# Three staged sender tiles in every four chunks, and a new order in chunk 0

### Which function is being tuned?

```python
# s, v: the 32 scalars and 32x3 vectors of a node
rhat = edge_vec / (norm(edge_vec) + 1e-12);  Y1 = sqrt(3) * rhat
emb  = exp(-0.5 * ((clip(r, 0, 1) - centers) * 7) ** 2) * sqrt(8) * (r <= 1)      # 8 per edge
w    = (silu(silu(emb @ w0 + b0) @ w1 + b1) @ w2 + b2).reshape(-1, 4, 32)          # weights of an edge
xs, xv = s @ W_up0 / sqrt(32), einsum("nmc,mk->nkc", v, W_up1) / sqrt(32)
ss, vv = xs[senders], xv[senders]                                                  # gather by sender
m0, m3 = w[:, 0] * ss, w[:, 3] * einsum("emc,ec->em", vv, Y1) / sqrt(3)
m1, m2 = w[:, 1, :, None] * ss[:, :, None] * Y1[:, None, :], w[:, 2, :, None] * vv
msg_s, msg_v = segment_sum([m0, m3], receivers), segment_sum([m1, m2], receivers)
out  = layernorm(x + project(msg_s, msg_v) / 16)
```

### What was edited?

Chunks are now taken in groups of four (QUAD). In a group the last tile of chunks 1, 2 and 3 is staged, in three buffers. SyncE fetches the first two buffers, 64 rows in each chunk, and ScalarE the third, 32 rows at the end of each chunk. Eight chunks instead of six (FIRST) take their senders from the columns made at the start. In chunk 0, VectorE makes the first half's messages ahead of chunk 1's edge columns. The third raw half is projected among chunk 0's work, through other PSUM banks, with ScalarE making the copies that VectorE made, where it was a block of its own ahead of chunk 1.

```diff
-SP_ROWS = 112
-ACT_ROWS = P - SP_ROWS
-SHARING = CHUNKS // 2 - 2
+QUAD = 4
+STAGES = QUAD - 1
+SHARING = CHUNKS // QUAD - 2
-FIRST = 6
+FIRST = 2 * QUAD
...
-        def in_stage(at):
-            return at is None or 1 <= at // 2 <= SHARING
-        def stages_next(at):
-            return at is None or at // 2 + 1 <= SHARING
+        def in_stage(at, j):
+            return j > 0 and (at is None or 1 <= at // QUAD <= SHARING)
+        def fills(at, ahead=1):
+            return at is None or 1 <= at // QUAD + ahead <= SHARING
...
         def _(sp):
+            def fetch(at, j, part):
+                i, half, ahead = ((1, 1, 0), (0, 0, 1), (0, 1, 1), (1, 0, 1))[j]
+                if fills(at, ahead):
+                    fetch_rows(sp, mybir.EngineType.SP, i, 64 * half + part.start, 64 * half + part.stop)
...
-                if b == 1 and stages_next(at):
-                    fetch(48, 80)
+                if j in (1, 3) and fills(at):
+                    sp.wait_ge(offsets_ready, STAGES * q + (j + 1) // 2)
+                    sp.sem_inc(turn_open, 1)
+                fetch(at, j, slice(0, 16))
                 if norms and from_chunk(at, LAG + 1) and has_next(at):
                     save_turn(c - LAG - 1, 1 - b)
-                if stages_next(at):
-                    if b == 0:
-                        sp.wait_ge(offsets_ready, k + 1)
-                        sp.sem_inc(turn_open, 1)
-                        fetch(0, 32)
-                    else:
-                        fetch(80, SP_ROWS)
+                fetch(at, j, slice(16, 32))
                 if has_next(at, 3):
                     load_rows(*after(k, b, 3), None if at is None else at + 3)
+                fetch(at, j, slice(32, 64))
                 if from_chunk(at, 1):
                     before, window = windows(c - 1, 2)
                     save_window(c - 1, before)
-                    if b == 0 and stages_next(at):
-                        fetch(32, 48)
                     sp.wait_ge(window_saved, 16 * c)
...
         def _(pool):
-                        if b == 1 and in_stage(at) and v == V - 1:
+                        if in_stage(at, j) and v == V - 1:
                             continue
...
         def _(pe):
+            def first_chunk(k, b):
+                third = list(raw_groups(2, 3))
+                def turned(i):
+                    transpose_edges(*third[i], to=win_ps)
+                def projected(i):
+                    g, _, _, v0, v1 = third[i]
+                    project_nodes(g, g % 2, [P] * (v1 - v0), to=upd_ps)
+                edge_weights(k, b, 0, 0, (0, 1))
+                turned(0)
+                edge_weights(k, b, 0, 0, (2, 3))
+                projected(0)
+                turned(1)
+                transpose_rows(0, 1, 1)
+                projected(1)
+                turned(2)
+                edge_weights(k, b, 0, 1, (0, 1))
+                projected(2)
+                turned(3)
+                hidden(0, 1, 1, 0)
+                projected(3)
+                for i in range(4):
+                    hidden(0, 1, 1, 1, (i,))
+                    if i == 0:
+                        pe.wait_ge(xT_copied, third[3][0] + 1)
+                    sum_messages(k, b, 0, 0, 4 * i, min(4 * i + 4, HALF_V))
+                edge_weights(k, b, 0, 1, (2, 3))
...
-                if at == 1:
-                    project_edges(raw_groups(2, 3))
+                if at == 0:
+                    first_chunk(k, b)
+                    return
...
         def _(act):
-                if b == 0 and in_stage(at):
-                    act.wait_ge(sp_gathered, 16 * SP_ROWS * k)
-                    act.wait_ge(act_gathered, 16 * ACT_ROWS * k)
-                    act.wait_ge(msg_ready, 4 * k)
-                    nc.scalar.activation(rows[1][1][:, HALF_V - 1, :], stage[:, :], ACT.Copy).then_inc(staged, 1)
-                if b == 0 and stages_next(at):
-                    act.wait_ge(senders_loaded, 16 * (k + 1))
-                    nc.scalar.activation(offset_list[0:1, :], sender_list[0:1, :], ACT.Copy, scale=float(ROW_BYTES))\
-                      .then_inc(offsets_ready, 1)
-                    act.wait_ge(offsets_ready, k + 1)
+                if j < STAGES:
+                    if in_stage(at, 1):
+                        act.wait_ge(fetched[j], 16 * P * q)
+                        act.wait_ge(msg_ready, 2 * c)
+                        nc.scalar.activation(rows[1 - b][1][:, HALF_V - 1, :], stage[j][:, :], ACT.Copy)\
+                          .then_inc(staged, 1)
+                    if fills(at):
+                        act.wait_ge(senders_loaded, 16 * STAGES * (q + 1))
+                        nc.scalar.activation(offset_list[j][0:1, :], sender_list[0:1, j, :], ACT.Copy,
+                                             scale=float(ROW_BYTES)).then_inc(offsets_ready, 1)
+                i = STAGES - 1
+                if j == i and fills(at):
+                    act.wait_ge(offsets_ready, STAGES * q + STAGES)
                     act.sem_inc(turn_open, 1)
-                    fetch_rows(act, mybir.EngineType.Activation, act_gathered, SP_ROWS, P)
+                if fills(at, 1 if j >= i else 0):
+                    first = 32 * ((j - i) % QUAD)
+                    fetch_rows(act, mybir.EngineType.Activation, i, first, first + 32)
...
         def _(dve):
-                if at == 1:
-                    for g, _, _, v0, v1 in raw_groups(2, 3):
-                        copy_xT(g, g % 2, n=(v1 - v0) * P)
+                if at == 0:
+                    messages(k, b, at, 0, q, j)
                 if has_next(at):
-                    edge_columns(*nxt, at_next)
+                    edge_columns(*nxt, at_next, q + (j + 1) // QUAD, (j + 1) % QUAD)
                 window_place(k, b, at)
-                messages(k, b, at, 0)
+                if at != 0:
+                    messages(k, b, at, 0, q, j)
```

More of the change, by code:

```diff
@@ L51 @@
 LAST_PARTS = (((0, 8, 1), (8, HALF_V, 2)), ((0, 8, 2), (8, 12, 2), (12, HALF_V, 2)))
-assert 2 * LAST_B <= 8 and CHUNKS % 2 == 0 and NODE_GROUPS % RING == 0 and LAG % 2 == 0
+assert 2 * LAST_B <= 8 and CHUNKS % QUAD == 0 and NODE_GROUPS % RING == 0 and LAG % QUAD == 0
 def spread(ap, axis, n):
@@ L148, in build @@
         idx = [sb(f"idx{b}", [P, V], I32) for b in range(2)]
-        sender_list = sb("sender_list", [1, P], I32)
-        offset_list = sb("offset_list", [1, P], I32)
+        sender_list = sb("sender_list", [1, STAGES, P], I32)
+        offset_list = [sb(f"offset_list{i}", [1, P], I32) for i in range(STAGES)]
         window_node = sb("window_node", [1, CHUNKS], I32)
-        stage = sb("stage", [P, FEAT])
+        stage = [sb(f"stage{i}", [P, FEAT]) for i in range(STAGES)]
         one_hot = [sb(f"one_hot{b}", [P, V, WINDOW]) for b in range(2)]
@@ L256, in build @@
         offsets_ready = sem("offsets_ready")
-        sp_gathered = sem("sp_gathered")
-        act_gathered = sem("act_gathered")
+        fetched = [sem(f"fetched{i}") for i in range(STAGES)]
         staged = sem("staged")
@@ L321, in each_chunk, with one, four @@
         def each_chunk(eng, body):
-            for c in range(FIRST):
[L326 to L336, removed]
+            def one(c, norms):
+                body(c // 2, c % 2, c, norms, c // QUAD, c % QUAD)
+            def four(q, norms):
+                for j in range(QUAD):
+                    body(2 * q + j // 2, j % 2, None, norms, q, j)
+            for c in range(FIRST):
+                one(c, False)
+            with eng.Fori(FIRST // QUAD, LAG // QUAD) as q:
+                four(q, False)
+            for c in range(LAG, LAG + QUAD):
+                one(c, True)
+            with eng.Fori(LAG // QUAD + 1, CHUNKS // QUAD - 2) as q:
+                four(q, True)
+            for c in range(CHUNKS - 2 * QUAD, CHUNKS):
+                one(c, True)
         def after(k, b, steps=1):
@@ new lines, in fills, with by_pool, fetch_rows @@
+        def fills(at, ahead=1):
+            return at is None or 1 <= at // QUAD + ahead <= SHARING
+        def by_pool(k, at, q, j, h):
+            if h == 0:
+                return 16 * HALF_V * k
+            if at is not None:
+                return 16 * sum(HALF_V - in_stage(c, c % QUAD) for c in range(j % 2, at, 2))
+            return 16 * (((2 * HALF_V - 2) * q + 2 if j % 2 else (2 * HALF_V - 1) * q + 1) + (HALF_V - j % 2) * (j // 2))
+        def fetch_rows(eng, engine, i, first, end):
+            for r in range(first, end, 16):
@@ L403, in fetch_rows @@
                 _, offsets = nc.values_load_multi_w_load_instructions(
-                    offset_list[0:1, j:j + 16], engines=[engine], min_val=0, max_val=(NODES - 1) * ROW_BYTES,
+                    offset_list[i][0:1, r:r + 16], engines=[engine], min_val=0, max_val=(NODES - 1) * ROW_BYTES,
                     skip_runtime_bounds_check_because="an edge's sender is a node")
-                for i, offset in enumerate(offsets):
```

(121 more changed lines are left out.)

### Where does the old version spend its time?

How to read it: one execution, slowest core, us unless ns; L and a number is a source line. 1 busy time by engine, 2 the same in 40 slices (tenths; PEclk the granted TensorE clock), 3 DMA queues, 4 the chain that set the end, 5 groups by cost and what they waited for, 6 DMA issues and landing times.

```text
span 3887.5 us, 71399 instructions
## 1 busy us (share of the span) xinstructions
PE 3174.8 (82%) x15646; PEld 2155.2 (55%) x15646; DVE 2668.5 (69%) x6635; ACT 1317.0 (34%) x2373; POOL 2900.8 (75%) x3088
## 2 busy tenths in 40 slices
PE   7888888888887878788888887888788888887887
PEld 6555555555555555555555555555555555555554
DVE  5777667666667667667666667667667666667666
ACT  4333333333333333333333333333333333333332
POOL 6777777777777777777777777777777777777775
PEclk9999888898888898888898888898888898888888
DMA  8222222222222222222222222222222222222221
GB/s 245 59 60 61 61 61 64 64 64 66 65 66 65 62 66 65 66 65 65 64 64 66 65 66 65 62 65 65 65 65 65 64 64 65 65 66 65 62 68 53
DMA packets 264842, 265.93 MB, mean 68 GB/s; under 512 B 117907, under 2 KB 215302, under 8 KB 264438
## 3 DMA queue, kind: packets, MB, share of 16 engines
q0 software_dynamic: 98272, 201.46, 20.2%
q1 hardware_dynamic: 151652, 55.20, 5.6%
q10 hardware_dynamic: 14642, 6.85, 0.6%
HBM read 241.41 MB, written 28.21 MB: 69 GB/s over the span
## 4 chain that ended last, share of the span: by engine, by line
POOL 69%; issue 24%; PE 3%; SPq 1%; DMA 1%; DVE 1%; POOLq 0%; ACT 0%; ACTq 0%; DVEq 0%
POOL rows L670 69%; SPq L407 1%; PE win_ps L826 1%; DMA x_ring<-in_x 1%; PE w_ps L717 1%; PE hid_ps L781 0%; PE w_ps L804 0%; PE hid_ps L785 0%; SPq L403 0%; PE hid_ps L708 0%; PE row_ps L741 0%; PE w_ps L800 0%; POOLq L332 0%; POOLq L658 0%; POOLq L660 0%
## 5 line engine op out<-in xcount | busy, mean ns | idle before, releaser
L670 POOL DMA_INDIRECT rows<-projected,idx x2905 | 2741.1, 944 | 891.1 <-issue 885.7
L1029 ACT ACTIVATE h<-hid_ps,bias 128x448 f32<-128x448 f32 x896 | 566.8, 633 | 1338.7 <-PE hid_ps L785 922.3
L804 PE MATMUL w_ps<-w_diag,h 128*128 128x256 f32 x3136 | 936.9, 423 | 0.0
L826 PE MATMUL win_ps<-msg,one_hot 128*64 128x256 f32 x6250 | 800.1, 388 | 0.0
L781 PE MATMUL hid_ps<-emb,w_groups 128*128 128x224 f32 x1792 | 555.1, 483 | 298.4 <-DVE emb L1261 293.9
L1331 DVE TENSOR_TENSOR dot<-rows,own_ps 128x1344 f32<-128x1344 f32 (+1 forms) x227 | 346.3, 1525 | 580.7 <-DMA rows<-projected,idx 580.6
L804 PEld LDWEIGHTS w_ps<-w_diag,h 128*128 128x128 f32 x3136 | 656.1, 216 | 146.5 <-issue 34.3
L781 PEld LDWEIGHTS hid_ps<-emb,w_groups 128*128 128x128 f32 x1792 | 468.1, 270 | 396.6 <-issue 313.9
L800 PE MATMUL w_ps<-b_rows,ones_bf 128*128 128x512 bf16 (+1 forms) x896 | 352.8, 394 | 379.6 <-DVE msg L1352 369.5
L826 PEld LDWEIGHTS win_ps<-msg,one_hot 128*64 128x64 f32 x6250 | 400.5, 136 | 472.6 <-issue 326.3
L1343 DVE TENSOR_TENSOR msg<-w_ps,rows 128x256 f32<-128x256 f32 (+1 forms) x896 | 343.6, 383 | 201.2 <-PE w_ps L804 200.8
(11 more groups left out here) (151 smaller groups left out, 2380.0 us busy)
## 6 DMA issues: line engine op xcount, KB each, us to landing
stage<-projected SPq DMA_DIRECT2D x6048, 0.5 KB
rows<-projected,idx POOLq DMA_INDIRECT x2905, 2.5
stage<-projected ACTq DMA_DIRECT2D x864, 0.5 KB
old_sum<-node_sum SPq DMA_DIRECT2D x112, 64.0 KB
node_sum<-new_sum SPq DMA_DIRECT2D x112, 64.0 KB
node_sum<-in_x SPq DMA_DIRECT2D x1, 6250.0 KB, 24.0
x_ring<-in_x ACTq DMA_DIRECT2D x24, 256.0 KB, 4.8
projected<-proj SPq DMA_DIRECT2D x24, 256.0 KB, 4.8
```

Source lines behind the costliest of these rows:

```text
L670: pool.indirect_dma_start(rows[b][h][:, v - h * HALF_V, :], None, rows_of[:, :], bass.IndirectOffsetOnAxis(ap=column[:, v:v + 1], axis=0))\
L804: last = nc.tensor.matmul(bank[:, 2 * P * j:2 * P * (j + 1)], h2[b][:, t * P:(t + 1) * P], w2_diag[:, :], start=False, stop=j == len(pairs ...
L826: last = nc.tensor.matmul(win_ps[s * WINDOW:(s + 1) * WINDOW, 0:MSG], one_hot[b][:, v, :], msg[h][:, v - h * HALF_V, 0:MSG], start=v < 2, ...
L1029: nc.scalar.activation(to[:, i * HCOL:(i + 1) * HCOL], hid_ps[n % 2][:, 0:HCOL], ACT.Silu, bias=bias01[:, layer:layer + 1]).then_inc(hid_c ...
```

### How fast was the old version?

| | before |
|---|---|
| median of three runs | 3891.0 us |
| profiled execution: its time, its span | 3889.39 us, 3887.5 us |
| busy share of TensorE, VectorE, ScalarE, GpSimd | 82%, 69%, 34%, 75% |
| mean granted clock of TensorE, of full speed | 0.891 |
| chain that ended last: gathers on GpSimd, their issue | 69%, 24% |

### What happened to the run time?

Slower: a run takes 8.1% more time than it did.

The changed kernel takes 4205.6 us (three runs, 4205.14 to 4205.71) against 3891.0 us: ratio 1.0806, 95% interval 1.0792 to 1.0821, so 314.6 us more.

The account below looks back on a forecast made before the run. The prediction took the ScalarE, VectorE and TensorE loop, 24.6 + 13.9 + 0.4, about 38.9 us a chunk, to outlast the gathers' 34.1; 104 x 4.5 = 470 us more, less at most 10 at the start, gave 4350 us, range 4150 to 4480.

Parts of the forecast that it names:

- the place between the last Silu and the next chunk's norms: ScalarE's slot for its 32 rows, claimed to lie in a loop through VectorE and TensorE closing once a chunk.
- The alternative that the prediction priced at 3855 us: ScalarE's fetch hides behind waits counted as work, gathers still bound the kernel, near 3855 us; faster was given 0.12.
- SyncE's larger share: SyncE's row fetches, claimed to grow little, from 112 rows in two chunks to 128; no time given.
- the only other limit: GpSimd's gathers, 1.251 us each with issue, claimed to need 34.1 us a chunk after the change.
- the 30 us of 24 fewer gathers: GpSimd: 78 tiles staged instead of 54, claimed to save 30.0 us if the gathers stay the limit.
- the loop: ScalarE, VectorE and TensorE, once a chunk: about 38.9 us, adding 470 us over 104 chunks with a fetch.
- The term of the fetch: ScalarE between last Silu and norms: 13.9 us for 32 rows, 0.4 for copies of stage and offsets.
- the rest of the loop: The loop without the fetch, from last Silu to last Silu less waits, taken as 24.6 us.
- An allowance of 1.5 us for all hidden waits: Estimated waiting for gathered rows inside the loop's 26.1 us, 1.5 us, taken off to give 24.6.
- The start: Chunk 0: projecting the third raw half there was claimed to save some 10 us at most.
- already ran nearly without a break: GpSimd's gathers at the start, claimed to have few stops, so chunk 0's new order saves 10 us at most.

### Why was the prediction right, and where it missed?

**The main cause** of the 314.6 us is the time that ScalarE takes to issue 32 single-row DMAs at the end of each chunk. With one DMA of 32 neighbouring rows in their place, and everything else as in the change, the kernel took 3891.6 us instead of 4205.6. This step of the prediction held: that the place between the last Silu and the next chunk's norms is not free, because ScalarE, VectorE and TensorE pass one chunk's work around a loop through it. In the changed kernel VectorE waited for ScalarE's squares 835.2 us (7.2 before), and the first layer's matmuls waited for VectorE's columns 1042.2 us (293.9 before). TensorE's clock does not explain it: its granted mean fell from 0.891 to 0.874, but from the Gaussian's start to the first layer's last Silu a chunk took 7.4 us on average between 1000 and 3600 us, and 9.1 before.

**That it is the place** was shown by moving half of the same single rows ahead of the second layer's Silus, where ScalarE had waited 5.0 us for TensorE: 3890.5 us, with as many rows issued as in the change. The alternative that the prediction priced at 3855 us, a fetch that hides behind waits, failed at the end of the chunk; with half of the fetch there and half in the wait, the slowdown is gone.

**SyncE's larger share** was called small, from 112 rows in two chunks to 128. For the measured outcome that was so: with SyncE's rows in blocks and ScalarE's one by one the kernel still took 4201.5 us. As a statement on limits it was wrong. With ScalarE's rows alone in one DMA, SyncE's list took 139.7 us on average for a group of four chunks, more than the 136.4 of its 109 gathers, and the kernel only came back to 3891.6 us; with both engines' rows in blocks the kernel took 3848.0 us, 136.1 a group. So the gathers, which the prediction took for the only other limit, had a second one just above them, and the 30 us of 24 fewer gathers would not have been had by relieving ScalarE alone. The prediction worked out no sum for SyncE.

**The size was too large:** 470 us were forecast for the loop, 314.6 were measured in all. The term of the fetch was nearly right: 13.9 us for the rows and 0.4 for the copies were forecast, and in four chunks in a row the time from the last Silu to the table load was 13.3, 13.1, 14.1 and 16.0 us, 14.1 on average. The mis-sized term is the rest of the loop, taken as 24.6 us. A group of four chunks measured 150.1 us, 37.5 a chunk, which leaves 23.4. The chunk before the change from which it was read still held waits: its stretch from `ln_sd` (the layer norm's square root, ScalarE's first instruction behind the table load) to the Gaussian's end took 4.7 us, and 2.9 in the changed kernel, where ScalarE is late and finds VectorE's clipped lengths ready. An allowance of 1.5 us for all hidden waits was some 1.2 us short, and 104 chunks make 125 us of that; the 0.2 us of the fetch make 20 more.

**The start:** at most 10 us were forecast, and some 4 us were found: with chunk 0 put back as before the kernel took 4210.0 us, and its first window was copied 3.9 us later. That the gathers "already ran nearly without a break" missed a stop of 12.82 us ahead of chunk 2's rows. It was 5.24 us in the changed kernel and 13.46 with chunk 0 put back, so the new order cut it, though the next stop grew from 2.8 to 5.0 us by it. While ScalarE sets the pace that is worth little.

### What carries over to other kernels?

An engine that is 34% busy can still sit in the loop that sets the pace: before it is given work, ask which instruction comes next in its order and who waits for that one. Put small DMAs where the issuing engine waits anyway; here 16 rows of the same fetch, moved by a few instructions, decided between 4205.6 and 3890.5 us. And price every queue that is given rows, also the one whose share grows little: the second limit, SyncE's list with 139.7 us for four chunks, stood under 4 us above the gathers that were to gain.

The Trainium skill's page "DMA: Bandwidth & Descriptors", section "Issuing engines are not separate DMA queues", says that starting DMAs on several engines saves only the sequencer's time to initiate them, which it calls usually small beside the DMA itself. This case differs in the second half: the time to initiate 32 rows of 512 bytes, 12.2 us, set the kernel's pace, and one DMA of as many neighbouring rows, which are not the senders', took 314 us off. The Trainium skill's page "Perfetto Trace Analysis", section "What "DMA-bound" means", counts among the bounds an issuing sequencer whose track is solid with DMAs; the trace agrees for SyncE's list, which took 139.7 us for four chunks when ScalarE was relieved, while SyncE's waits in that run came to some 351 of 3896 us, 142 of them for its own stores.

### What did the runs show of the hardware that was not expected?

SyncE's single rows did not slow ScalarE's visibly: ScalarE's 32 rows took 12.2 us on average beside them and 12.1 beside SyncE's blocks. And the last of four chunks in a group kept ScalarE 15.3 to 16.0 us between the last Silu and the table load in the steady part, against 13.1 to 14.4 in the others. In one where it was 16.0, 2.7 us lie between the last row and the table load, and why was not tried.
